# Graph attention on one core: the bias leaves the projection's matmuls for VectorE, and ScalarE makes the first masks

### What does this kernel compute?

```python
h_prime = (x @ weight.T).reshape(n, heads, f_out)
alpha_src = jnp.sum(h_prime * att_src, axis=-1)
alpha_dst = jnp.sum(h_prime * att_dst, axis=-1)
C = alpha_src[None, :, :] + alpha_dst[:, None, :]
tau = adj_t * jnp.exp(jnp.maximum(0.2 * C, C))
att_weights = tau / jnp.sum(tau, axis=1, keepdims=True)
z = jnp.einsum('mnh,nhf->mhf', adj_t * att_weights, h_prime)
return layernorm(x + z.reshape(n, heads * f_out) + bias)
```

### What was edited?

The bias row and its matmuls go. The bias is loaded to all partitions, scaled once, and VectorE adds it while it moves the features out of PSUM; ScalarE no longer moves them. ScalarE makes its share of the compares of the first groups during the projection, and the number of such early groups goes from 4 to 6, with 2 of 4 compares each on VectorE (all 4 before). Of the first chunk's adjacency loads only the first 8 of 16 units are issued at once; each later one waits for masks. The second pair's values are made 14 groups behind the first pair's instead of 10, the first three stores of values become one, and the second chunk's first loads no longer wait for all products. The two high parts become one instruction. In `dve_share`, VectorE takes one more compare in up to three groups of pass 1, and in groups 8 and 14 of each later even pass.

```diff
@@ -45,17 +45,19 @@
     RING = 6
     UNIT = 2
     UPC = NG // UNIT
+    AHEAD = 8
     XB = 8
     NXB = NT // XB
     RX = 4
-    EARLY = 4
+    EARLY = RING
 
 
 
     FIRST_PARTS = [(0, 2), (2, 4), (4, 8)] + [(t, t + 8) for t in range(8, NT, 8)]
     PARTS = sorted([(a // G, 0, a, b) for a, b in FIRST_PARTS] +
-                   [(a // G + 10, 1, a, a + 8) for a in range(0, NT, 8)])
+                   [(a // G + 14, 1, a, a + 8) for a in range(0, NT, 8)])
     NP = len(PARTS)
+    NPE = sum(p[0] < EARLY for p in PARTS)
     PX = 8 * HP * W
 
     scratch = nc.dram_tensor("dst_scores_dram", (H, N), F32, kind="Internal").ap()
@@ -110,13 +112,17 @@
 
         return sum(split(n // NG, n % NG) for n in range(i))
 
+    def part_of(s, n):
+
+        return next(r for r in range(NP) if PARTS[r][1] == s and PARTS[r][2] <= n < PARTS[r][3])
+
     def dve_share(k, g):
 
         if k == 0:
-            return 4 if g < EARLY else 1
+            return 2 if g < EARLY else 1
         if g % 2 or g == 4:
-            return 2 if k % 2 and g == 21 else 1
-        return 1 if k % 2 == 0 and g in (8, 14, 16) else 2
+            return 2 if k % 2 and g == 21 or k == 1 and g % 8 == 5 else 1
+        return 1 if k % 2 == 0 and g == 16 else 2
 
     with ExitStack() as ctx:
         def sb(name, shape, dt):
@@ -133,6 +139,8 @@
         vals16 = vals_raw[:].bitcast(FP16)
         vals = vals16.rearrange("p (t h w) -> p t h w", t=NT, h=HP)
         vals_x = vals.rearrange("p t h w -> p (t h) w")
+
+        vals_b = vals_x.rearrange("p x (k w) -> p x k w", k=3)[:, :, 0:3:2]
 
         xt_sb = vals_raw[:, 0:N]
         masks_raw = sb("masks_raw", [P, RING * HP * G * MC // 4], F32)
@@ -174,7 +182,7 @@
         max_col = sb("max_col", [H, 1], F32)
         max_diag = sb("max_diag", [H, H], F32)
         ones = sb("ones", [H, P], F32)
-        bias_row = sb("bias_row", [1, F + 2 * H], F32)
+        bias_b = sb("bias_b", [P, F], F32)
 
 
         setup = drow_raw[:, 1]
@@ -204,8 +212,8 @@
         ident_zeroed = sem("ident_zeroed")
         ident_ready = sem("ident_ready")
         ones_set = sem("ones_set")
-        bias_zeroed = sem("bias_zeroed")
         bias_loaded = sem("bias_loaded")
+        bias_scaled = sem("bias_scaled")
         att_proj = sem("att_proj")
         w_ext_ready = sem("w_ext_ready")
         projected = sem("projected")
@@ -310,8 +318,8 @@
                     sp.dma_start(xt_sb[:, b * XB * P:(b + 1) * XB * P], xT_b[b]).then_inc(xt_loaded[b], 16)
 
             load_xt(range(1))
-            sp.wait_ge(bias_zeroed, 1)
-            sp.dma_start(bias_row[:, 0:F], bias.rearrange("(a f) -> a f", a=1)).then_inc(bias_loaded, 16)
+            sp.dma_start(bias_b[:], bias.rearrange("(a f) -> a f", a=1).to_broadcast([P, F])).then_inc(
+                bias_loaded, 16)
             load_xt(range(1, NXB - 2))
             sp.wait_ge(first_ready, 1)
             sp.dma_start(first_scores, d_tr_first[0:HP * FIRST]).then_inc(first_stored, 16)
@@ -337,11 +345,13 @@
             sp.wait_ge(flat_w_ready, 1)
             load_scores(1)
             load_x(0)
-            for r, (_, s, a, b) in enumerate(PARTS):
+            for r in range(2, NP):
+
+                _, s, a, b = PARTS[r]
+                cols = value_columns(0 if r == 2 else a, b)
                 sp.wait_ge(vals_ready, r + 1)
-                sp.dma_start(vals_dram[s][:, value_columns(a, b)], vals16[:, value_columns(a, b)]).then_inc(
-                    vals_stored, 16)
-                sp.wait_ge(vals_stored, 16 * (r + 1))
+                sp.dma_start(vals_dram[s][:, cols], vals16[:, cols]).then_inc(vals_stored, 16)
+                sp.wait_ge(vals_stored, 16 * (r - 1))
             for k in range(NPS):
                 if k >= 2 and k % 2 == 0:
 
@@ -367,7 +377,6 @@
 
         @block.gpsimd
         def _(pool):
-            nc.gpsimd.memset(bias_row[:], 0.0).then_inc(bias_zeroed, 1)
             nc.gpsimd.memset(ident, 0.0).then_inc(ident_zeroed, 1)
             pool.wait_ge(ident_zeroed, 1)
             nc.gpsimd.affine_select(out=ident, in_=ident, compare_op=ALU.not_equal, fill=1.0, base=0,
@@ -390,11 +399,15 @@
             pool.wait_ge(half_set, 1)
             pool.wait_ge(xt_loaded[NXB - 1], 16)
             for u in range(UPC):
+                if u >= AHEAD:
+
+                    pool.wait_ge(masks_ready, UNIT * (u - AHEAD) + 1)
                 load_adj(0, u)
-
-            pool.wait_ge(products_ready, 2 * NP)
             for c in range(1, NCH):
                 for u in range(UPC):
+                    if c == 1:
+
+                        pool.wait_ge(products_ready, 2 * part_of(1, u * UNIT * G) + 2)
 
 
                     pool.wait_ge(slot_free, NG * (2 * c - 1) + 3 * u + UNIT)
@@ -405,15 +418,6 @@
 
         @block.scalar
         def _(act):
-            def copy_features(b):
-                act.wait_ge(projected, b + 1)
-                act.wait_ge(scores_copied, b + 1)
-                src = psum[:, 4 * (b % 2):4 * (b % 2 + 1), 0:2 * (F + 2 * H)].rearrange(
-                    "p a (t f) -> p a t f", t=2)
-                nc.scalar.activation(
-                    feat[:, b * XB:(b + 1) * XB].rearrange("p (a t) f -> p a t f", t=2), src[:, :, :, 0:F],
-                    ACT.Copy, scale=HI_SCALE * LO).then_inc(feat_copied, 1)
-
             def high_parts(r):
                 _, s, a, b = PARTS[r]
                 xs = slice(a * HP, b * HP)
@@ -421,12 +425,11 @@
                 if s:
 
                     act.wait_ge(slot_free, b // G)
-                    act.wait_ge(vals_stored, 16 * (1 + max(
-                        q for q in range(NP) if PARTS[q][1] == 0 and PARTS[q][3] <= b)))
-                for i, o in enumerate((0, VA)):
-                    last = nc.scalar.activation(vals_x[:, xs, o:o + W], prods[:, r % 2, i, 0:(b - a) * HP],
-                                                ACT.Copy, scale=1.0 / LO)
-                last.then_inc(highs_ready, 1)
+                    act.wait_ge(vals_stored, 16 * (part_of(0, b - 1) - 1))
+
+                nc.scalar.activation(
+                    vals_b[:, xs, :, 0:W].rearrange("p x k w -> p k x w"), prods[:, r % 2, :, 0:(b - a) * HP],
+                    ACT.Copy, scale=1.0 / LO).then_inc(highs_ready, 1)
 
             def compare(k, g):
                 i = NG * k + g
@@ -453,8 +456,11 @@
                                                 scale=1.0 / LO)
                 last.then_inc(lows_out, 1)
 
-            for b in range(NXB):
-                copy_features(b)
+            act.wait_ge(first_thresholds, 1)
+            for g in range(EARLY):
+                compare(0, g)
+            act.wait_ge(half_set, 1)
+            nc.scalar.activation(warm[:], half[:, 0], ACT.Exp)
             act.wait_ge(s_shifted, 1)
             nc.scalar.activation(pq_exp[:, 0], s_shift, ACT.Exp)
             nc.scalar.activation(pq_exp[:, 1], s_shift, ACT.Exp, scale=SLOPE).then_inc(exps_ready, 1)
@@ -462,15 +468,13 @@
             nc.scalar.activation(flat_w[:], flat_arg, ACT.Exp).then_inc(flat_w_ready, 1)
             high_parts(0)
             high_parts(1)
-            nc.scalar.activation(warm[:], s_max1[:, 0:1], ACT.Sigmoid)
-            high_parts(2)
-            act.sem_inc(act_masks, EARLY)
-            act.wait_ge(drow_loaded[0], 16)
+            nc.scalar.activation(warm[:], half[:, 0], ACT.Sigmoid)
+            for r in range(2, NPE + 1):
+                high_parts(r)
             act.wait_ge(thresholds, 1)
-            high_parts(3)
             for i in range(EARLY, NG * NPS):
                 compare(i // NG, i % NG)
-                for r in range(3, NP - 1):
+                for r in range(NPE, NP - 1):
                     if PARTS[r][0] == i:
                         high_parts(r + 1)
                 if i >= NG and i % NG == 3:
@@ -522,6 +526,9 @@
                 if not early:
                     last.then_inc(dve_masks, EARLY)
 
+
+            dve.wait_ge(bias_loaded, 16)
+            nc.vector.tensor_scalar(bias_b[:], bias_b[:], HI_SCALE * LO, None, ALU.mult).then_inc(bias_scaled, 1)
             for b in range(NXB):
                 dve.wait_ge(projected, b + 1)
                 src = psum[:, 4 * (b % 2):4 * (b % 2 + 1), 0:2 * (F + 2 * H)].rearrange(
@@ -535,21 +542,32 @@
                 nc.vector.tensor_copy(d_col[:, :, b * XB:(b + 1) * XB].rearrange("p h (a t) -> p a t h", t=2),
                                       src[:, :, :, F + H:F + 2 * H]).then_inc(scores_copied, 1)
                 if b == 0:
-                    dve.wait_ge(scores_copied, 1)
-                    nc.vector.tensor_scalar(s_neg[:, 0:EARLY * G], s_col[:, 0:EARLY * G], -1.0, None,
-                                            ALU.mult).then_inc(first_thresholds, 1)
+                    dve.wait_ge(bias_scaled, 1)
+                for t in range(2):
+                    dst = feat[:, b * XB:(b + 1) * XB].rearrange("p (a t) f -> p a t f", t=2)[:, :, t]
+                    last = nc.vector.scalar_tensor_tensor(
```

(54 more changed lines are left out.)

### What did one profiled run look like?

One profiled execution on the slowest core, in us unless ns is written; L12 is line 12 of the kernel. 1 busy time (PEld: TensorE's weight loads), 2 busy tenths in 40 slices (PEclk: granted clock), 3 DMA queues, 4 the chain that ended last, 5 costly groups with the idle time before them and its releaser, 6 DMA issues.

```text
span 1492.2 us, 59313 instructions
## 1 busy us (share of the span) xinstructions
PE 1407.9 (94%) x27660; PEld 1398.2 (94%) x27660; DVE 1352.6 (91%) x1673; ACT 1386.6 (93%) x1272; POOL 138.5 (9%) x137
## 2 busy tenths in 40 slices
PE   8777699999999999999999999999999999999997
PEld 7676699999999999999999999999999999999897
DVE  0579898899998999999999989999989999989997
ACT  1289999999999999999999999999999999999994
POOL 3000010010000200000201000200002000012000
PEclk8589999999999999999999999999999999999999
DMA  6983299944878827889728888548789266685200
GB/s 163 117 172 137 92 141 133 139 93 121 78 69 126 130 69 129 72 103 113 112 83 116 71 105 128 96 110 94 69 124 134 68 116 57 83 116 110 78 2 16
DMA packets 91216, 152.45 MB, mean 102 GB/s; under 512 B 3789, under 2 KB 78298, under 8 KB 90970
## 3 DMA queue, kind: packets, MB, share of 16 engines
q0 software_dynamic: 59136, 67.12, 50.9%
q1 hardware_dynamic: 31834, 81.54, 15.8%
HBM read 332.66 MB, written 17.31 MB: 235 GB/s over the span
## 4 chain that ended last, share of the span: by engine, by line
ACT 44%; PE 43%; DVE 1%; issue 1%; POOLq 0%; DVEq 0%; POOL 0%
ACT masks_raw L441 43%; PE psum L833 27%; PE psum L837 10%; PE psum L842 6%; ACT stage L449 0%; DVE stage L643 0%; DVE bn L674 0%; ACT vals L427 0%; POOLq L121 0%; DVE stage L646 0%; DVE flat L579 0%; DVE stage L657 0%; DVE stage L653 0%; DVE stage L664 0%; DVE x_res L670 0%
## 5 line engine op out<-in xcount | busy, mean ns | idle before, releaser
L833 PE MATMUL psum<-vals,masks_raw 128*128 128x132 f16 (+1 forms) x16384 | 1351.8, 214 | 62.9 <-DVE masks_raw L621 36.6
L441 ACT ACTIVATE masks_raw<-drow,s_steep 128x1280 fp8e4<-128x1280 f32 (+2 forms) x1148 | 1338.8, 1270 | 7.6 <-PE psum L842 6.9
L833 PEld LDWEIGHTS psum<-vals,masks_raw 128*128 128x128 fp8e4 x16384 | 1196.2, 97 | 67.6 <-issue 37.3
L837 PE MATMUL psum<-vals,adj 128*128 128x132 f16 x5376 | 963.6, 222 | 1.7 <-issue 1.7
L621 DVE TENSOR_TENSOR masks_raw<-masks_raw,adj 128x2560 uint16<-128x2560 uint16 (+2 forms) x448 | 613.7, 1370 | 35.1 <-issue 34.6
L510 DVE TENSOR_SCALAR masks_raw<-drow,s_neg 128x1280 fp8e4<-128x1280 f32 (+2 forms) x644 | 516.4, 827 | 17.0 <-PE psum L842 11.2
L837 PEld LDWEIGHTS psum<-vals,adj 128*128 128x128 fp8e4 x5376 | 519.4, 97 | 1.9 <-issue 1.9
L842 PE MATMUL psum<-vals,flat 128*128 128x66 f16 x3712 | 235.8, 192 | 0.4 <-issue 0.4
L842 PEld LDWEIGHTS psum<-vals,flat 128*128 128x128 fp8e4 x3712 | 226.4, 96 | 0.3 <-issue 0.3
L380 POOL DMA_DIRECT2D adj<-in_adj_dram x112 | 90.9, 822 | 1214.1 <-PE psum L842 915.8
L842 PE MATMUL psum<-vals,adj 128*128 128x66 f16 x1920 | 180.4, 192 | 1.1 <-issue 1.1
(11 more groups left out here) (59 smaller groups left out, 215.3 us busy)
## 6 DMA issues: line engine op xcount, KB each, us to landing
adj<-in_adj_dram POOLq DMA_DIRECT2D x80, 640.0 KB, 10.6
vals<-vals_dram SPq DMA_DIRECT2D x48, 792.0 KB, 4.9
drow<-dst_scores_dram SPq DMA_DIRECT2D x10, 1280.0 KB, 9.7
vals_dram<-vals SPq DMA_DIRECT2D x15, 792.0 KB, 3.3
adj<-in_adj_dram POOLq DMA_DIRECT2D x16, 512.0 KB, 8.3
adj<-in_adj_dram POOLq DMA_DIRECT2D x16, 384.0 KB, 30.2
vals<-in_xT_dram SPq DMA_DIRECT2D x8, 512.0 KB, 5.8
x_res<-in_x_dram SPq DMA_DIRECT2D x5, 640.0 KB, 4.7
```

Of the source, the lines that this page charges most:

```text
L441: last = nc.scalar.activation(masks[:, i % RING, h, t, 0:width(k)], d[:, h], ACT.Sigmoid, scale=STEEP, bias=s_steep[:, n, hh:hh + 1], satu ...
L833: nc.tensor.matmul(psum[:, bank, o:o + w], masks[:, i % RING, h, t, js], vals[:, n, h, 0:w], start=n == 0 and o == 0, stop=False, skip_gro ...
L837: return nc.tensor.matmul(o, adj8[:, n, js], vals[:, n, :, VA:VT], start=False, stop=n == NT - 1, skip_group_check=True)
```

### How fast was the old version?

| | |
|---|---|
| median of 3 runs | 1498.47 us (1493.2 to 1501.38) |
| the profiled execution's own time | 1494.02 us |
| its span in the profile | 1492.2 us |
| TensorE (PE) busy | 1407.9 us, 94% |
| ScalarE (ACT) busy | 1386.6 us, 93% |
| VectorE (DVE) busy | 1352.6 us, 91% |
| chain that ended last | ACT 44%, PE 43% of the span |
| adjacency loads (software queue) | 50.9% of 16 DMA engines' span |

### What happened to the run time?

New time over old: 0.9627, so faster.

The changed kernel takes 1440.93 us (median, 1439.38 to 1441.86), the kernel before, run beside it, 1498.05 us (1493.2 to 1501.38). The ratio is 0.9627, with a 95% interval of 0.9608 to 0.9646: 57 us faster, where 33 us were forecast. The profiled execution has a span of 1440.1 us, 52 us under the one before, whose own time (1494.02 us) lay near the fast end of its runs.

The account below looks back on a forecast made before the run. It took TensorE to bound the projection, VectorE to limit pass 0's compare gain, and ScalarE, with TensorE just below, the later even passes: -24.6 + 4 - 6 - 2 - 4 = -33 us, 1498.5 to 1465 us, range 1452 to 1480.

Parts of the forecast that it names:

- -24.6 us of matmuls: Projection, where TensorE works almost without a gap: removing the bias matmuls saves their 24.6 us.
- +4 us for VectorE's additions: Between projection batches, before the maximum and behind the exponentials: VectorE's feature additions and two more early compares cost 4 us.
- nothing for ScalarE's early compares: Projection: ScalarE's twelve early compares, 10.0 us, fit beside it and cost nothing.
- -6 us for the wait for stores: Pass 0: stores meet fewer loads in flight and fewer wait for each other, saving 6 us.
- -2 us for compares: Pass 0: ScalarE makes six compares fewer, -5.0 us, of which only 2 us count because VectorE limits this.
- the limit by VectorE: Pass 0: VectorE, 84 of 97 us busy, gets the parts earlier and limits the compares' gain to 2 us.
- forecast -4 us: Later passes: two compares move to VectorE in six even passes, saving 4 us together.
- TensorE's 103.1 us are the floor just below the 106, under 1 us a pass: Later even passes: TensorE's floor and VectorE's lost slack keep the gain under 1 us a pass, more in the short one.
- The other side that was named: Each group: VectorE finishes last and TensorE waits; with delayed values and a falling clock, about 1500 us; slower 0.02.

### Why the kernel gained 57 us where 33 were forecast

The main cause is the bias matmuls' removal. With the 64 one-row matmuls (128 records in the profile) put back into the changed kernel, and nothing else, it took 1466.6 us instead of 1440.9: 25.7 of the 57 us. The direction was forecast rightly, and so was the place; the sum was too small in three terms.

**The setup: forecast -24.6 us of matmuls and +4 us for VectorE's additions, together -20.6; measured -28.0.** The step that failed is that the matmuls that stay keep their length. They took 27.5 us before (mean of a record 397 ns) and 17.1 us after (299 ns), 10.4 us that the sum did not have; with the one-row matmuls put back they took 24.5 us. The granted clock of TensorE shows why. Before the change, with TensorE busy throughout (stretch, length, PE, PEld, DVE, ACT, POOL busy us, granted clock, DMA share, GB/s):

```profile
26.00:34.00 8.00, 8.00 (x42) 7.37 (x41) 0.31 (x2) 1.20 (x2) 8.00 (x12) 0.62 0.93 77
34.00:42.00 8.00, 8.00 (x34) 7.50 (x34) 1.87 (x5) 1.02 (x1) 3.73 (x6) 0.50 1.16 105
```

and after, in the stretch where the last five batches end:

```profile
18.00:26.00 8.00, 7.89 (x68) 7.65 (x66) 7.25 (x20) 4.49 (x5) 5.81 (x8) 1.00 0.91 189
```

0.50 is the level of 1.2 GHz, 1.00 that of 2.4 GHz. The lengths of the matmuls bear this out, with one correction. TensorE's timeline before:

```profile
5.97 3.96 PE L799 MATMUL psum<-bias_row,ones 1*128 1x136 f32 x16 [0.95 <-DMA bias_row<-in_L_gnn_bias_dram]
9.86 4.00 PE L804 MATMUL psum<-drow,vals 128*128 128x136 f32 x16
...
16.07 2.12 PE L804 MATMUL psum<-drow,vals 128*128 128x136 f32 x16
...
33.35 4.00 PE L804 MATMUL psum<-drow,vals 128*128 128x136 f32 x16
```

A batch took 2.12 us at the high level and 4.00 us at the low one. The first two rows have the long form although the clock column reads 1.00 up to 20 us, so at the very start that column is not to be trusted. TensorE was thus slow until about 14 us, fast up to about 21 us, and then slow for most of the time to 58 us, while it worked almost without a pause. After the change it was slow for only about the first 2.5 us of the projection, and fast to its end at 26 us, with a pause of 1.4 us at 13 us. An estimate from these rows: the 16 batches of before would have taken 34 us at 2.12 us each instead of 52.1, so some 18 us of that stage were the low clock, in the bias matmuls' 24.6 us as well as in the others' 27.5.

The Trainium skill, TensorE: Matmul & The Clock Gate, section "What's actually happening", says that the throttled state is the default and that activity releases it. The trace agrees at the start, where 4.00 us become 2.12. It does not agree later: the engine was 8.00 of 8.00 us busy at 0.50. What pulled the clock down there is open. Traffic is not needed for it: with the one-row matmuls put back, the clock was 0.50 from 16 to 18 us with a DMA share of 0.00, and in the kernel before it was 1.00 from 46 to 48 us with a share of 1.16. But fewer float32 matmuls in a row, a shorter stage, and the end of the one-row form (1x136 instead of 128x136) came together in this change; no run had full matmuls in place of the one-row ones.

The +4 us for VectorE was too small as well. The matmuls' rows shrank by 35.0 us and the exponentials came 28.0 us sooner, which leaves 7.0 us. About 1 us of this is overlap, which the two rows of before count twice. The projection starts 1.0 us later, after a wait for its load of x. VectorE holds TensorE up for 1.4 us in it instead of 0.4. The last batch is read 0.8 us after TensorE has ended it, because VectorE is still at a compare. The way from there to the exponentials grew from 4.4 to 7.6 us: VectorE's two additions of 0.64 us stand there, but the exponentials' input is ready 4.2 us after the read, and ScalarE, with its twelve early compares until 32.8 us and a table load of 1.3 us, starts them 3.3 us later still. So "nothing for ScalarE's early compares" was wrong by about 3 us, though leaving them to VectorE was no better: with the old arrangement the exponentials started 2.1 us later.

The addition's length can be had beforehand: the Trainium skill, VectorE: DVE Perf Modes, section on the TRN2 errata, gives 120 cycles and one per element at 0.96 GHz for a read of PSUM, an estimate of 0.66 us for 512 elements by that page. The trace agrees: the sixteen additions have a mean of 0.68 us and fill 10.2 us, 0.64 us each.

**Pass 0: forecast -6 us for the wait for stores and -2 us for compares, because VectorE would limit the pass; measured -15.1.** The step that failed is the limit by VectorE. It is busy for 83.5 of 85.0 us in the pass's steady part, but ScalarE is busy for 85.0, and the chain that ended last runs over ScalarE alone (issue is time in which the engine waited for nothing that the profile shows):

```profile
by line: ACT masks_raw L444 80.6%; ACT vals L430 14.5%; issue 5.8%
```

So every microsecond less on ScalarE counted, and its rows add up to the 15.1 us (6.5, 2.5, 2.5, 2.2 and 1.4, as follows).

The wait of 6.5 us went, as forecast. Two reasons were given for that, fewer loads in flight and fewer stores that wait for each other. The first showed nothing: with all loads issued at once the time was the same (1440.9 us). With the second pair's values also made 10 groups behind again it was 4.0 us longer, with a wait of 2 us. The rest of the wait is left to the second reason: the three first stores had followed each other from 69.4 to 96.2 us and are one store now. That was concluded and not run alone.

The early compares alone were worth 2.8 us of the whole time (1443.7 us with the old arrangement), 1.8 us of it in this stretch, near the forecast -2; that the size was right was luck, since its reason was not. The sum had no term for the rest. ScalarE's steady work starts 15.0 us behind the exponentials and at group 6; before, it started 17.5 us behind them (2.5 us) and at group 5, so that three compares (2.5 us) more stood in its steady part. In that part it makes the high parts of 12 parts of the values instead of 13, each in one instruction instead of two, 2.2 us less together. The single instruction is about 1 us of these, and nothing that the whole time shows (1441.4 us with two). It also no longer waits 1.4 us for VectorE's products at the end of the pass. Products are made two parts ahead now instead of one, which is the part of the change that would do that; this was only argued and not run alone.

**Later passes: forecast -4 us; measured -9.8 in the trace behind pass 1, and 8.6 us longer with the old shares put back (1449.5 us).** The step that failed is "TensorE's 103.1 us are the floor just below the 106, under 1 us a pass". The row itself leaves 2.9 us between them. Two compares of 1.27 us on ScalarE are 2.5 us, and that is what each even pass won (two of them, measured between first copies of sums, went from 108.5 and 109.2 us to 105.9 and 106.7). VectorE lost half of its slack and not all: 103.5 of 106 us for 101.0. The even passes now lie between two floors: TensorE is busy for 106.0 us of this one and ScalarE for 104.5, and the chain that ended last runs over ScalarE in four of the six, for 95% of this one, and over TensorE in the other two. The odd passes are bound by TensorE (95% of the chain in one of them), and with the new shares they are 6.1 us longer together than with the old ones, while both mask makers wait longer for TensorE (7.2 us in one of these passes for 1.6). The forecast had no term for that. Why an odd pass is longer when the even one ahead of it ends sooner was not isolated.

Pass 1 came out 0.8 us longer, not shorter, in spite of its three compares less on ScalarE; with the old shares put back it was 0.9 us shorter. It varied between 70.7 and 73.5 us over the variants, so its compares show no gain, and whether they cost anything is open.

Together the three terms are 7.4, 7.1 and 5.8 us too small by the traces, less 0.8 us in pass 1: 33 us become 52, the difference of the spans. The remaining 5 us up to the 57 of the medians are the choice of executions: the profiled one of before was 4 us faster than its median, that of the changed kernel 0.9 us slower.

The other side that was named, VectorE last in each group and a gain of nothing, did not appear: TensorE's idle time ahead of the mask matmuls that the AND on VectorE ended went from 36.6 to 29.4 us over the whole span.

### What carries over to other kernels?

When instructions are taken out of a stage, price the ones that stay again too: look at the granted clock of the stretch and at the lengths of the instructions in it, and work out the sum at both of its levels; here the survivors gave 10 us on top of the removed 25. An engine at 98% beside one at 100% need not limit: look which of them the chain runs over, subtract from that one, and read the room to the next floor from the row (106.0 less 103.1 is 2.9 us, more than the 2.5 us that were moved). Then ask what the neighbouring passes give back; here it was 6.1 of 14.5 us. Transfers that wait for each other cost their landing times in series (16.8, 5.7 and 4.2 us here, for 11.7 us of a single one in their place); count them before blaming the traffic.

### What did the runs show of the hardware?

TensorE's granted clock fell to 0.50 while it executed float32 matmuls without a pause, and not only when it was idle: 0.50 from 30 to 44 us of the kernel before with 100% busy, while with half as many matmuls it stayed at 1.00 up to the end of the projection. A batch of 8 float32 matmuls (16 records) took 2.12 us at 1.00 and 4.00 us at 0.50. Up to about 14 us of the kernel before the clock column read 1.00 and the batches still took 3.96 and 4.00 us, so the column has to be checked against the lengths at the start of a run.

Two 198 KB stores of the kernel before took 16.8 and 5.7 us to land while the adjacency loads filled the engines (DMA share 1.14 to 1.15), against 3.3 us for most of the 792 KB stores once those loads were done.
